# A graph transformer block on one core: how duplicate edges are found, where they are scattered, and who adds a bias

## The chip, the cores and the metric

The kernel runs on one core of one Trainium2 chip. The metric is the device time of one execution in microseconds; three executions of the kernel before took 398.28, 398.99 and 399.96 us, median 398.99 us. The engines are PE (TensorE), DVE (VectorE), ACT (ScalarE), POOL (GpSimd) and SP (SyncE, which here only issues DMAs).

## The reference, cut to what matters

```python
def _build_mask(edge_index, edge_type, edge_type_weights, dtype):
    src, dst = (edge_index[0], edge_index[1])
    w = jax.nn.softplus(edge_type_weights)
    mask = jnp.full((N, N), -jnp.inf, dtype=dtype)
    mask = mask.at[src, dst].set(w[edge_type - 1])
    diag = jnp.diagonal(mask)
    mask = mask.at[idx, idx].set(jnp.where(jnp.isneginf(diag), w[3], diag))
...
q, k, v = x @ wq.T + bq, x @ wk.T + bk, x @ wv.T + bv
q2, k2, v2 = ...                    # a second projection of each, 16 heads of 64
attn = softmax(q2 @ k2.T / 8 + mask)
x = x + (attn @ v2) @ wo.T + bo     # on layernorm(x)
x = x + ffn(layernorm(x))           # silu gate, two gelu layers of 512, out
```

N is 384 nodes, E is 12288 edges, the features are 1024 wide. Among edges with the same (src, dst) the last in the list sets the mask cell. Everything is float32; the kernel reaches it by splitting each operand into a high and a low float32r part and adding three products.

## The kernel before, in words

The 72 weight units of 128x1024 stream from HBM into a ring of four (`stage`), are split by ACT (`w_hi`, L493) and DVE (`w_lo`, L690; L774 for the first ones, L457 on POOL during attention) and multiplied by PE. In order of time there are: the first layer norm and its transposes; the projections V, inner V, Q and K (units 0 to 31, L1105 and L1119); attention, two heads at a time (L1186 scores, L1199 transposes, L1209 weighted sum); the output projection (L1119), the second layer norm, and the feed-forward part (L1320, L1355). The order on each engine is written out by hand and held by semaphores.

The mask is made beside the projections. An edge has a code, 384 src + dst. POOL scatters the edges' values into a table in HBM, 128 edges (a tile) per indirect DMA, 96 of them (L444). The order in which the cells of one DMA land is not fixed, and neither is that of DMAs in flight together, so no two edges of the same cell may be in one window of tiles. DVE therefore compares each edge's code with those that come after it within the window (L794) and sends an edge that has a later duplicate to a spare cell (`keep` L801, `locate` L807). It does so for three tiles per unit, once per weight unit, in `compare(u)`, u = 0 to 31.

Before the change there are two tables (the first half and the second half of the list) and a window of two tiles: tile t goes to table t % 2, a scatter waits for the one four before it (`scattered[t % FLYING]`), and the comparison is 256 columns wide. The comparison needs the codes along the free dimension, the same in all 128 partitions (`rows`). For that DVE makes the codes in natural order (L754, L757), ACT writes them to HBM (L510), and SP reads them back as broadcasts to all partitions (L324, L336, L338), in groups of up to 2x896 columns, two buffers. The codes as columns (`ecode`) are made by POOL (L420 to L433). `later` is a 0/1 pattern that keeps the later edges alone.

Behind the last scatter POOL waits for all of them and reads the tables back (L448 to L452), the first 128 nodes first. DVE lays table 1 over table 0 (`lay_over`: `present` L951, a predicated copy L956), puts the missing diagonal cells in (L959, L962) and gives the first masked scores (L890), which PE and ACT wait for.

The bias bo of the output projection is loaded as a broadcast by SP (L346) and added to `xs` by POOL (L476, three times 128x1024) between its last work of attention and the feed-forward units. DVE's `residual` (L985) waits for it (`xbo`), and so does SP at L381, which has the load of w3_s and of the weight units 60 to 63 (L385) behind that wait.

## Time and profile before

| | us |
|---|---|
| median of three runs | 398.99 |
| the profiled execution, its own time | 401.59 |
| span of the profiled execution | 399.9 |
| PE busy | 360.9 |
| DVE busy | 292.2 |
| ACT busy | 207.8 |
| POOL busy | 202.3 |
| POOL in the 96 scatters (L444) | 107.1 |
| mean granted TensorE clock | 0.953 |

The profile is one execution; its span is what the engines' records cover, its own time is 1.7 us longer. The busy time of an engine tells how much it did, not whether anything waited for it; for that there are the waits (who sat idle until whom), the chain that ended last, and the timeline. A wait for several semaphores is put down to the one that, by the records, came last. A DMA_INDIRECT row on POOL is the time in which POOL issues one scatter; the data lands later. Of the DMA queues, SP's moved 53.53 MB and POOL's 1.24 MB. The slices of the page are 10 us each; PE is busy at 9 tenths or more in nearly all slices from 30 to 170 us, at 0 in the one from 170, at 5 in the one from 180.

### The profile page before, as it was taken

To read this page: it belongs to the slowest core of one execution; us is meant where nothing else is said; L and a number is where in the kernel's file an instruction comes from. 1 tells how busy PE (TensorE), PEld (TensorE's weight loads), DVE (VectorE), ACT (ScalarE), POOL (GpSimd) and SP (SyncE) were. 2 spreads that over 40 slices of the span, in tenths; PEclk is the share of its full clock that TensorE was granted. 3 is DMA by queue.
4 is the path that set the end of the run, shared out by engine and by line. 5 is a ranking of instruction groups with operands and counts; after the bars stand their busy time and mean duration, and the time that the engine had idled before them with its cause. 6 is when DMAs were issued, how large, how long until landed. Compare 5 with 4: busy or idle time off the path is not lost.

```text
span 399.9 us, 6103 instructions
## 1 busy us (share of the span) xinstructions
PE 360.9 (90%) x1934; PEld 330.8 (83%) x1934; DVE 292.2 (73%) x772; ACT 207.8 (52%) x366; POOL 202.3 (51%) x165
## 2 busy tenths in 40 slices
PE   7779999999999999805999999999899978999896
PEld 6679988889999999804998898898777856899774
DVE  4878789777776775408497797887875998787737
ACT  3935353333434334303588788788865733754540
POOL 6235576677777777750234333432440900899300
PEclk9889999999999999955999999999999999799899
DMA  7499769854646455631131342333344075250004
GB/s 244 192 318 242 211 124 299 247 181 126 223 134 200 143 159 158 179 84 41 48 97 55 93 136 63 92 111 88 93 140 177 2 224 195 64 174 30 0 2 157
DMA packets 20780, 55.42 MB, mean 139 GB/s; under 512 B 5616, under 2 KB 6800, under 8 KB 20752
## 3 DMA queue, kind: packets, MB, share of 16 engines
q1 hardware_dynamic: 16624, 53.53, 42.5%
q0 software_dynamic: 3424, 1.24, 1.5%
q10 hardware_dynamic: 704, 0.30, 0.3%
q8 instruction: 16, 0.26, 0.2%
q14 instruction: 12, 0.10, 0.1%
HBM read 49.05 MB, written 2.85 MB: 130 GB/s over the span
## 4 chain that ended last, share of the span: by engine, by line
PE 28%; DVE 17%; DMA 17%; POOL 16%; issue 14%; ACT 5%; DVEq 1%; ACTq 0%; POOLq 0%
POOL table L444 13%; DMA table<-evalue,cell 12%; PE bank L1320 9%; PE bank L1105 9%; DVE prob L890 3%; PE bank L1355 3%; PE bank L1209 3%; POOL xs L476 3%; PE bank L1186 2%; PE bank L1199 2%; DMA rows<-codes 2%; DVE stats L699 2%; ACT q L577 1%; DVE k_lo L870 1%; ACT prob L583 1%
## 5 line engine op out<-in xcount | busy, mean ns | idle before, releaser
L444 POOL DMA_INDIRECT table<-evalue,cell x96 | 107.1, 1115 | 53.9 <-issue 22.9
L457 POOL TENSOR_TENSOR w_lo<-stage,w_hi 128x1024 fp32r<-128x1024 f32 x14 | 33.5, 2396 | 74.6 <-ACT w_hi L493 74.6
L493 ACT ACTIVATE w_hi<-stage 128x1024 fp32r<-128x1024 f32 x56 | 58.9, 1054 | 19.8 <-PE bank L1119 17.8
L1105 PE MATMUL bank<-xt_hi,w_hi 128*128 128x384 f32 x184 | 62.3, 339 | 2.2 <-DVE w_lo L774 2.2
L1105 PE MATMUL bank<-xt_hi,w_lo 128*128 128x384 f32 x184 | 62.2, 338 | 0.0
L1105 PE MATMUL bank<-xt_lo,w_hi 128*128 128x384 f32 x184 | 62.0, 337 | 0.0
L690 DVE TENSOR_TENSOR w_lo<-stage,w_hi 128x1024 fp32r<-128x1024 f32 x39 | 49.8, 1278 | 5.3 <-ACT w_hi L493 5.2
L539 ACT ACTIVATE qk_hi<-bank,col 128x384 f32 (+1 forms) x24 | 13.9, 581 | 62.8 <-PE bank L1105 62.8
L1105 PE MATMUL bank<-qk_hi,w_lo 128*128 128x384 f32 x128 | 44.3, 346 | 0.0
L1105 PE MATMUL bank<-qk_hi,w_hi 128*128 128x384 f32 x128 | 44.2, 345 | 0.0
L1105 PE MATMUL bank<-qk_lo,w_hi 128*128 128x384 f32 x128 | 43.7, 341 | 0.0
L583 ACT ACTIVATE prob<-prob,negmax 128x384 f32<-128x384 f32 x48 | 29.2, 610 | 27.7 <-DVE negmax L890 27.5
L794 DVE SCALAR_TENSOR_TENSOR junk<-rows,ecode,later 128x256 bf16<-128x256 f32 (+1 forms) x96 | 41.3, 479 | 1.5 <-DMA rows<-codes 1.5
L906 DVE TENSOR_TENSOR pt_lo<-bank,pt_hi 128x384 fp32r<-128x384 f32 x48 | 24.4, 548 | 21.0 <-ACT pt_hi L589 21.0
L1105 PEld LDWEIGHTS bank<-xt_hi,w_hi 128*128 128x128 f32 x184 | 35.1, 191 | 2.5 <-DVE w_lo L774 2.5
L1105 PEld LDWEIGHTS bank<-xt_lo,w_hi 128*128 128x128 f32 x184 | 35.1, 191 | 0.0
L1105 PEld LDWEIGHTS bank<-xt_hi,w_lo 128*128 128x128 f32 x184 | 35.0, 190 | 0.0
L811 DVE SCALAR_TENSOR_TENSOR qk_lo<-bank,col,qk_hi 128x384 fp32r<-128x384 f32 x24 | 14.8, 618 | 24.2 <-ACT qk_hi L539 24.2
L1186 PE MATMUL bank<-k_hi,q 128*128 128x384 f32 x48 | 17.4, 362 | 16.4 <-DVE negmax L890 16.3
L890 DVE CUSTOM_DVE_ANT_0 prob<-bank,mask 128x384 f32<-128x384 f32 x48 | 24.7, 546 | 0.7 <-DVE mask L962 0.7
L1105 PEld LDWEIGHTS bank<-qk_hi,w_lo 128*128 128x128 f32 x128 | 24.8, 193 | 0.0
L1105 PEld LDWEIGHTS bank<-qk_hi,w_hi 128*128 128x128 f32 x128 | 24.7, 193 | 0.0
(153 smaller groups left out, 844.2 us busy)
## 6 DMA issues: line engine op xcount, KB each, us to landing
stage<-in_weights SPq DMA_DIRECT2D x64, 512.0 KB, 4.1
rows<-codes SPq DMA_DIRECT2D x6, 896.0 KB, 7.2
stage_b<-in_weights SPq DMA_DIRECT2D x8, 512.0 KB, 6.5
xs<-in_x SPq DMA_DIRECT2D x3, 512.0 KB, 4.7
table<-evalue,cell POOLq DMA_INDIRECT x96, 3.9
k_hi<-k_hi SPq DMA_DIRECT2D x8, 192.0 KB, 4.3
k_lo<-k_lo SPq DMA_DIRECT2D x8, 192.0 KB, 4.8
out<-yt SPq DMA_DIRECT2D x6, 256.0 KB, 2.0
```

The costliest lines, as they stand in the source:

```text
L444: pool.indirect_dma_start(out=table, out_offset=bass.IndirectOffsetOnAxis(ap=cell[:, t:t + 1], axis=0), in_=evalue[:, t:t + 1], in_offset= ...
L457: pool.tensor_tensor(w_lo[:, slot], stage[:, slot], f32(w_hi[:, slot]), ALU.subtract).then_inc(lo_ready, 1)
L493: nc.scalar.activation(w_hi[:, slot], stage[:, slot], ACT.Copy).then_inc(hi_ready, 1)
L583: nc.scalar.activation(prob[:, hh, s], prob[:, hh, s], ACT.Exp, scale=-1.0, bias=negmax[:, hh, s:s + 1], accum_out=psums[:, hh, s:s + 1]). ...
L690: nc.vector.tensor_tensor(w_lo[:, slot], stage[:, slot], f32(w_hi[:, slot]), ALU.subtract).then_inc(lo_ready, 1)
L794: nc.vector.scalar_tensor_tensor(out=junk[:, d, 0:w], in0=rows[:, g % 2, table_of, lo:lo + w], scalar=ecode[:, t:t + 1], in1=later[:, 0:w] ...
L811: nc.vector.scalar_tensor_tensor(out=qk_lo[:, tile], in0=bank[uu][:, 0:NODES], scalar=col[:, bass.ds(bias, 1)], in1=f32(qk_hi[:, tile]), o ...
L890: nc.vector.tensor_tensor_reduce(prob[:, hh, s], bank[2 + s][:, 0:NODES], mask8[:, s], -SCALE, 3e38, ALU.add, ALU.min, negmax[:, hh, s:s + ...
L906: nc.vector.tensor_tensor(pt_lo[:, m], bank[PROB_BANKS[hh][m]][:, 0:NODES], f32(pt_hi[:, m]), ALU.subtract).then_inc(pt_l, 1)
L1105: last = nc.tensor.matmul(dst[:, 0:NODES], wp[:, slot, w], ap[:, a0 + k], start=n == 0, stop=n == last_n)
L1186: last = nc.tensor.matmul(bank[2 + s][:, 0:NODES], q2[:, j % 2, h % 2, s * P:(s + 1) * P], k2[:, j % 2, h % 2], start=n == 0, stop=n == 1)
L1320: last = nc.tensor.matmul(dst[:, 0:NODES], hi[:, u % RING, columns(k)], acts[m][:, a0 + k], start=k == 0 and m == 0, stop=k == kt - 1 and ...
```

## The change

The codes along the free dimension are no longer sent through HBM. The host lays out src and dst of the tiles four times, turned by 0, 32, 64 and 96 partitions (`edge_turns`, 128x2x384, in place of `src_dst` and `edge_cols`); ACT loads them and the types apart. POOL makes all 384 code columns of them. For each unit DVE takes 12 code columns (3 tiles in 4 turns), each repeated 32 times, and transposes them in blocks of 32x32 (`turn_codes`), which gives each partition the 4x32 = 128 codes of its own tile, in an order that is turned by its quadrant; `later` is built to match, by four memsets and four selects on POOL. The comparison is with the own tile alone, 128 columns in place of 256. The table is fourfold: tile t goes to table t % 4, still waiting for the scatter four before it, so that one table has one scatter in flight. SP fills four tables in place of two and POOL reads back four, DVE lays three over the first.

SP's broadcasts of codes, its wait for them at the start, ACT's write of them and DVE's two instructions for them are gone. `first_split_lo(1)` stands ahead of the first comparison, where it stood behind it. The bias is added to `xs` in SBUF by three accumulating DMAs that POOL issues behind the read-back of the tables; the three additions on POOL, the load of bo, and SP's wait ahead of the load of w3_s are gone.

```diff
-TABLES = 2
-PART = EDGES // TABLES
-WINDOW = 2
-FLYING = TABLES * WINDOW
-GROUP = 6
-GROUP_COLS = (GROUP + WINDOW - 1) * P
-FIRST_COLS = (WINDOW + 1) * P
+TABLES = 4
+TURNS = P // 32
...
-                    if g == 0 and uu == 0:
-                        sp.dma_start(rows[:, 0, :, FIRST_COLS:GROUP_COLS],
-                                     code_parts[:, FIRST_COLS:GROUP_COLS].partition_broadcast(P)).then_inc(rows_in[0], 16)
-                    if uu == 2 and g + 1 < PART // (GROUP * P):
-                        if g:
-                            sp.wait_ge(cmp_done, TABLES * GROUP * g)
-                        load_rows(g + 1)
             sp.dma_start(col[:], cols).then_inc(cols_in, 16)
-            sp.wait_ge(codes_out, 16)
-            def load_rows(g):
-                width = min(GROUP_COLS, PART - GROUP * P * g)
-                sp.dma_start(rows[:, g % 2, :, 0:width], rows_of(g)).then_inc(rows_in[g % 2], 16)
-            sp.dma_start(rows[:, 0, :, 0:FIRST_COLS], code_parts[:, 0:FIRST_COLS].partition_broadcast(P)).then_inc(rows_first, 16)
             sp.dma_start(stage[:, AHEAD], weights[AHEAD]).then_inc(w_in[AHEAD], 16)
-            sp.wait_ge(consts, 5)
+            sp.wait_ge(consts, 4)
             for t in range(TABLES):
                 sp.dma_start(table_nat[:, t], mask8[:]).then_inc(table_in, 16)
...
-            sp.dma_start(rowvec[:], bo.partition_broadcast(P)).then_inc(bo_in, 16)
...
-            sp.wait_ge(xbo, NT)
...
+            for r in range(TURNS):
+                if r:
+                    pool.wait_ge(later_set, r)
+                pool.memset(later[0:P - 32 * r, r], 1.0).then_inc(later_set, 1)
+            for q in range(TURNS):
+                pool.wait_ge(later_set, TURNS + q)
+                own_turn = later[32 * q:32 * q + 32, 0]
+                pool.affine_select(out=own_turn, in_=own_turn, compare_op=ALU.is_gt, fill=0.0, base=0,
+                                   pattern=[[1, 32]], channel_multiplier=-1).then_inc(later_set, 1)
+            pool.wait_ge(later_set, 2 * TURNS)
+            pool.wait_ge(turns_in, 16)
+            pool.tensor_copy(turns[:], turns_i[:]).then_inc(e_ready, 1)
...
+            pool.tensor_scalar(codes[:], turns[:, 0], float(NODES), None, ALU.mult).then_inc(e_ready, 1)
+            pool.wait_ge(types_in, 16)
+            pool.tensor_copy(types[:], types_i[:]).then_inc(e_ready, 1)
+            pool.wait_ge(e_ready, 5)
+            pool.tensor_tensor(codes[:], codes[:], turns[:, 1], ALU.add).then_inc(e_ready, 1)
...
-                if t >= FLYING:
-                    pool.wait_ge(scattered[t % FLYING], 16 * (t // FLYING))
+                if t >= TABLES:
+                    pool.wait_ge(scattered[t % TABLES], 16 * (t // TABLES))
                 pool.indirect_dma_start(out=table, out_offset=bass.IndirectOffsetOnAxis(ap=cell[:, t:t + 1], axis=0),
-                                        in_=evalue[:, t:t + 1], in_offset=None).then_inc(scattered[t % FLYING], 16)
+                                        in_=evalue[:, t:t + 1], in_offset=None).then_inc(scattered[t % TABLES], 16)
             for landed in scattered:
-                pool.wait_ge(landed, 16 * (ETILES // FLYING))
+                pool.wait_ge(landed, 16 * (ETILES // TABLES))
             pool.dma_start(mask8[:, 0], table_nat[:, 0, 0]).then_inc(mask_in[0], 16)
-            pool.dma_start(over[:, :, 0], table_nat[:, 1:TABLES, 0]).then_inc(mask_in[0], 16)
+            pool.dma_start(over[:, :, 0], table_nat[:, 1:3, 0]).then_inc(mask_in[0], 16)
+            pool.dma_start(over_last[:, 0], table_nat[:, 3, 0]).then_inc(mask_in[0], 16)
             pool.dma_start(mask8[:, 1:NT], table_nat[:, 0, 1:NT]).then_inc(mask_in[1], 16)
             for t in range(1, TABLES):
-                pool.dma_start(over[:, t - 1, 1:NT], table_nat[:, t, 1:NT]).then_inc(mask_in[1], 16)
+                pool.dma_start(over_of(t)[:, 1:NT], table_nat[:, t, 1:NT]).then_inc(mask_in[1], 16)
+            pool.wait_ge(normed, 4)
+            pool.wait_ge(normed_2, 2)
+            for n in range(NT):
+                pool.dma_start(xs[:, n], bo.partition_broadcast(P), accum_op=ALU.add).then_inc(xbo, 16)
...
-            pool.wait_ge(bo_in, 16)
-            for s in range(NT):
-                pool.wait_ge(normed, 2 * s + 2) if s < 2 else pool.wait_ge(normed_2, 2)
-                pool.tensor_tensor(xs[:, s], xs[:, s], rowvec[:], ALU.add).then_inc(xbo, 1)
...
-            act.dma_start(nat_i[:], src_dst.rearrange("t p f -> p t f")).then_inc(nat_in, 16)
-            act.dma_start(ecol_i[:], edge_cols).then_inc(ecol_in, 16)
+            act.dma_start(turns_i[:], edge_turns).then_inc(turns_in, 16)
+            act.dma_start(types_i[:], edge_types).then_inc(types_in, 16)
...
-                        act.wait_ge(code_nat, 1)
-                        act.dma_start(codes_nat, ncode[:]).then_inc(codes_out, 16)
...
-            nc.vector.tensor_copy(nat_f[:], nat_i[:]).then_inc(nat_ready, 1)
-            nc.vector.scalar_tensor_tensor(out=ncode[:], in0=nat_f[:, 0], scalar=float(NODES), in1=nat_f[:, 1],
-                                           op0=ALU.mult, op1=ALU.add).then_inc(code_nat, 1)
...
+            def turn_codes(u):
+                slots = slice(PER_UNIT * TURNS * u, PER_UNIT * TURNS * (u + 1))
+                nc.vector.transpose(out=rows[:, u % 2], in_=codes[:, slots].unsqueeze(2).to_broadcast([P, PER_UNIT * TURNS, 32])
+                                    ).then_inc(rows_ready, 1)
             def compare(u):
+                dve.wait_ge(rows_ready, u + 1)
                 for d in range(PER_UNIT):
                     t = PER_UNIT * u + d
-                    table_of, tile = t % TABLES, t // TABLES
-                    g, lo = tile // GROUP, P * (tile % GROUP)
-                    if t == 0:
-                        dve.wait_ge(rows_first, 16)
-                    if table_of == 0 and tile % GROUP == (0 if g else 2):
-                        dve.wait_ge(rows_in[g % 2], 16 * (g // 2 + 1))
-                    w = min(WINDOW * P, PART - P * tile)
                     nc.vector.scalar_tensor_tensor(
-                        out=junk[:, d, 0:w], in0=rows[:, g % 2, table_of, lo:lo + w], scalar=ecode[:, t:t + 1],
-                        in1=later[:, 0:w], op0=ALU.is_equal, op1=ALU.mult, accum_out=cnt[:, d:d + 1]).then_inc(cmp_done, 1)
+                        out=junk[:, d], in0=rows[:, u % 2, TURNS * d:TURNS * (d + 1)], scalar=codes[:, TURNS * t:TURNS * t + 1],
+                        in1=later[:], op0=ALU.is_equal, op1=ALU.mult, accum_out=cnt[:, d:d + 1]).then_inc(cmp_done, 1)
+                if u + 1 < ETILES // PER_UNIT:
+                    turn_codes(u + 1)
...
-            dve.wait_ge(consts, 8)
-            dve.wait_ge(e_ready, 15)
+            first_split_lo(1)
+            dve.wait_ge(later_set, 2 * TURNS)
+            dve.wait_ge(e_ready, 16)
+            turn_codes(0)
             compare(0)
             keep(0)
-            first_split_lo(1)
             locate(0)
...
-                    nc.vector.tensor_scalar(present[:, t], over[:, t, s], -0.5 * ABSENT, None, ALU.is_gt).then_inc(found, 1)
+                    nc.vector.tensor_scalar(present[:, t], over_of(t + 1)[:, s], -0.5 * ABSENT, None, ALU.is_gt).then_inc(found, 1)
                 for t in range(TABLES - 1):
                     dve.wait_ge(found, (TABLES - 1) * s + t + 1)
                     if t:
                         dve.wait_ge(laid, (TABLES - 1) * s + t)
-                    nc.vector.copy_predicated(mask8[:, s], present[:, t], over[:, t, s]).then_inc(laid, 1)
+                    nc.vector.copy_predicated(mask8[:, s], present[:, t], over_of(t + 1)[:, s]).then_inc(laid, 1)
...
-            dve.wait_ge(mask_in[0], 32)
+            dve.wait_ge(mask_in[0], 48)
...
-            dve.wait_ge(xbo, NT)
+            dve.wait_ge(xbo, 16 * NT)
```

DVE at the start, from the eight splits of the transposed input (`xt_lo`) to the first cells, before:

```order
L741 TENSOR_TENSOR xt_lo<-bank,xt_hi 128x384 x8
L794 SCALAR_TENSOR_TENSOR junk,cnt<-rows,ecode,later 128x256 x3
L801 SCALAR_TENSOR_TENSOR kept<-cnt,eshift 128x3
L774 TENSOR_TENSOR w_lo<-stage,w_hi 128x1024
L807 TENSOR_TENSOR cell<-kept,spare 128x3
```

and after:

```order
L723 TENSOR_TENSOR xt_lo<-bank,xt_hi 128x384 x8
L751 TENSOR_TENSOR w_lo<-stage,w_hi 128x1024
L763 STREAM_TRANSPOSE rows<-codes 128x384
L771 SCALAR_TENSOR_TENSOR junk,cnt<-rows,codes,later 128x128 x3
L763 STREAM_TRANSPOSE rows<-codes 128x384
L780 SCALAR_TENSOR_TENSOR kept<-cnt,eshift 128x3
L786 TENSOR_TENSOR cell<-kept,spare 128x3
```

The split of weight unit 1 has moved ahead of the first comparison, and there is one transposition ahead of each three comparisons, that of the next unit behind them.

POOL from the scatters to its first work in attention, before:

```order
L444 DMA table<-evalue,cell 295424x1 x96
L448 DMA mask_58<-table 128x384
L449 DMA over<-table 128x384
L450 DMA mask_58<-table 128x2x384
L452 DMA over<-table 128x2x384
```

and after:

```order
L428 DMA table<-evalue,cell 590336x1 x96
L432 DMA mask_58<-table 128x384
L433 DMA over<-table 128x2x384
L434 DMA over_last<-table 128x384
L435 DMA mask_58<-table 128x2x384
L437 DMA over<-table 128x2x384 x2
L437 DMA over_last<-table 128x2x384
L442 DMA xs<-in_bo 128x1024 x3
```

Four loads of the tables have become seven, of twice the bytes in all, and the three additions of the bias to `xs` stand behind them as DMAs. DVE has, for each of the three node tiles, three `present` and three predicated copies in place of one each.

## Rows read from the trace of the kernel before

**Rows 1.** the page, chain that ended last, shares by line
```profile
POOL table L444 13%; DMA table<-evalue,cell 12%; PE bank L1320 9%; PE bank L1105 9%; DVE prob L890 3%; PE bank L1355 3%; PE bank L1209 3%; POOL xs L476 3%; PE bank L1186 2%; PE bank L1199 2%; DMA rows<-codes 2%; DVE stats L699 2%; ACT q L577 1%; DVE k_lo L870 1%; ACT prob L583 1%
```

**Rows 2.** waits of PE: us, times, longest us
```profile
PE bank L1186 <- DVE negmax L890: 16.3, 3, 13.1
...
PE bank L1105 <- DVE w_lo L774: 2.2, 1, 2.2
```

**Rows 3.** timeline of POOL: start us, us, operation [idle before <-releaser]
```profile
50.01 0.96 POOL L444 DMA_INDIRECT table<-evalue,cell  x1 [2.49 <-DVE cell L807]
...
75.95 1.94 POOL L444 DMA_INDIRECT table<-evalue,cell  x1 [2.30 <-DMA table<-evalue,cell]
...
136.15 1.25 POOL L444 DMA_INDIRECT table<-evalue,cell  x1 [0.30 <-issue]
...
172.83 0.96 POOL L444 DMA_INDIRECT table<-evalue,cell  x1 [0.30 <-issue]
```

**Rows 4.** timeline of DVE: the cells of units 4, 7 and 31
```profile
45.59 0.16 DVE L807 TENSOR_TENSOR cell<-kept,spare 128x3 int32<-128x3 f32 x1
...
58.01 0.16 DVE L807 TENSOR_TENSOR cell<-kept,spare 128x3 int32<-128x3 f32 x1
...
154.86 0.15 DVE L807 TENSOR_TENSOR cell<-kept,spare 128x3 int32<-128x3 f32 x1
```

**Rows 5.** SP's timeline, then the page's DMA issues: KB, us to landing
```profile
41.59 0.43 SPq L336 DMA_DIRECT2D rows<-codes  x1
...
69.28 0.43 SPq L336 DMA_DIRECT2D rows<-codes  x1
...
stage<-in_weights SPq DMA_DIRECT2D x64, 512.0 KB, 4.1
...
rows<-codes SPq DMA_DIRECT2D x6, 896.0 KB, 7.2
```

**Rows 6.** timeline of DVE, laying the second table over the first
```profile
178.97 0.36 DVE L951 TENSOR_SCALAR present<-over 128x384 int32<-128x384 f32 x1 [11.12 <-DMA over<-table]
...
181.84 0.36 DVE L951 TENSOR_SCALAR present<-over 128x384 int32<-128x384 f32 x1 [0.43 <-DMA over<-table]
...
182.24 0.59 DVE L956 COPY_PREDICATED mask<-present,over 128x384 f32<-128x384 int32 x1
...
186.07 0.56 DVE L890 CUSTOM_DVE_ANT_0 prob<-bank,mask 128x384 f32<-128x384 f32 x1 [0.22 <-DVE mask L962]
```

**Rows 7.** the page's GB/s per slice; POOL and DVE at the start
```profile
GB/s 244 192 318 242 211 124 299 247 181 126 223 134 200 143 159 158 179 84 41 48 97 55 93 136 63 92 111 88 93 140 177 2 224 195 64 174 30 0 2 157
...
11.12 1.69 POOL L433 TENSOR_SCALAR is_type<-place_of 128x96 f32<-128x96 f32 x4
...
20.55 0.48 DVE L794 SCALAR_TENSOR_TENSOR junk<-rows,ecode,later 128x256 bf16<-128x256 f32 x1 [1.54 <-DMA rows<-codes]
```

**Rows 8.** timeline of POOL, DVE and PE around the output projection
```profile
310.36 10.17 POOL L476 TENSOR_TENSOR xs<-xs,rowvec 128x1024 f32<-128x1024 f32 x3
...
310.35 4.58 DVE L690 TENSOR_TENSOR w_lo<-stage,w_hi 128x1024 fp32r<-128x1024 f32 x2 [1.61 <-ACT w_hi L493]
...
320.56 1.89 DVE L985 TENSOR_TENSOR xs<-bank,xs 128x512 f32<-128x512 f32 x3 [1.04 <-POOL xs L476]
...
324.28 1.21 DVE L690 TENSOR_TENSOR w_lo<-stage,w_hi 128x1024 fp32r<-128x1024 f32 x1
...
331.19 0.68 DVE L985 TENSOR_TENSOR xs<-bank,xs 128x512 f32<-128x512 f32 x1
...
307.38 0.40 PE L1119 MATMUL bank<-w_hi,xt_hi 128*128 128x512 f32 x1
...
323.52 0.39 PE L1119 MATMUL bank<-w_hi,xt_lo 128*128 128x512 f32 x1
...
325.54 0.50 PE L1119 MATMUL bank<-w_hi,xt_hi 128*128 128x512 f32 x1 [1.64 <-DVE w_lo L690]
```

**Rows 9.** timeline of DVE, a comparison of 128 columns
```profile
151.17 0.35 DVE L794 SCALAR_TENSOR_TENSOR junk<-rows,ecode,later 128x128 bf16<-128x128 f32 x1
```

81 lines of the change are left out of this document (35 added, 46 removed).

## The prediction, made before the changed kernel was run

> **What bounds the kernel now.** I read the chain that ended last first. Its largest parts are the scatters on POOL, 13% of the span, and their landing, 12% [rows 1]; PE's parts come behind them. So for a good part of the span the end is set by the table of edges and not by the products. Next the waits of PE: 16.3 us in three waits for DVE's first masked scores, 13.1 us of it in one [rows 2]. That is the whole of PE's large idle time, from 168.4 to 187 us. In the attention part and behind it PE's work starts from the moment the mask is there, so what happens before 168 us on PE counts only through the mask.
>
> Then the scatters themselves. A scatter occupies POOL 0.96 us and the next follows 0.30 us later, 1.26 us in all [rows 3]; 96 of them from the first cells on could end much earlier than 172.8 us. The cells of the last unit are ready at 154.9 us [rows 4], the last scatter is issued at 172.8 us: it is 18.0 us late, of which 2.5 us (two scatters) is its place in the unit. Where does the delay of 15.4 us come from? At 50.01 us POOL begins a scatter after 2.49 us of idle time put down to a cell, but unit 4's cells were there at 45.6 us [rows 3, 4]; it was the scatter four before, which landed late. SP had issued a broadcast of codes at 41.59 us, and such a broadcast takes 7.2 us to land where a weight unit takes 4.1 [rows 5]. The same again at 75.95 us, 2.30 us of idle time and an issue of 1.94 us, behind the broadcast of 69.28 us [rows 3, 5]. By unit 10 the delay is there, and it stays: the scatter at 136.15 us takes 1.25 us because it starts inside one of DVE's splits of 1.21 us [rows 8], and once per unit this holds POOL to DVE's own rhythm of three scatters in (154.86 - 58.01)/24 = 4.04 us [rows 3, 4]. POOL doesn't catch up.
>
> Last, the output projection. POOL adds the bias in three additions, 10.17 us, from 310.36 us on, and beside them two of DVE's splits take 4.58 us, where the one at 324.28 us takes 1.21 [rows 8]. DVE's residual waits for POOL until 320.56 us, and PE then waits 1.64 us for a split that stands behind it [rows 8].
>
> **The change part by part.**
>
> The start. DVE waits 1.54 us for the codes until 20.55 us and compares for 1.4 us before the split that PE waits 2.2 us for [rows 2, 7]. With the split first, that wait goes: PE's unit 1 could begin 2.2 us sooner. Against it the edge data that ACT loads grows by some 200 KB beside the loads of x, at 244 GB/s [rows 7] 0.8 us on the first layer norm. I take -1.5 us for PE and for all cells that follow it, with -0.3 and -3 as the ends (the second if PE's clock, which falls after that wait, no longer does). POOL's preparation ends at 12.8 us now [rows 7]; 384 columns in place of 96 in three instructions and eight small ones more add 2 to 4 us, and DVE asks for it at 21 us: nothing, by 4 us of cover. Four tables are filled in place of two, 1.2 MB more, but SP no longer waits for the codes before it and issues them some 9 us earlier: nothing, or up to 2 us on the first scatter, which the gap behind the third takes up.
>
> The comparisons. Per unit of three tiles three comparisons of 256 columns (0.48 us each [rows 7], 0.40 apart) become three of 128 (0.35 us [rows 9], 0.27 apart): 1.2 to 0.8 us. One transposition of 384 columns is added. No row shows one; the nearest are instructions of 384 columns, 0.36 and 0.59 us [rows 6]. I take 0.45 us, so a unit costs DVE what it did, 1.25 us. The upper end is 2 us, six of the shorter row; DVE would then need 0.8 + 2.0 for the codes, 1.2 for the split of the weights and some 0.6 for that of the projection, 4.6 us a unit in place of 4.04, and over 24 units the cells would come up to 13 us later.
>
> The Trainium skill, "VectorE: DVE Perf Modes", section "The three transpose paths", gives 311 ns for 128x128 bf16 in such blocks; an estimate from it for three times the columns is 0.6 to 0.9 us. That would take 0.2 to 0.5 us a unit out of DVE's idle time of about 1 us a unit and change no sum.
>
> The scatters. With no broadcasts the waits behind them go. The delay grows to about 2 us by unit 3, before the first late landing, and I let it be 4.5 us at the end: 2.0, some 1.5 in the stretch from unit 8 on, where cells come faster than POOL scatters, and 1 for late landings behind weight units. The last scatter then leaves at 154.86 - 1.5 + 4.5 + 2.5 = 160.4 us, 12.4 us earlier than 172.83. Ends: a delay of 1 (16 us earlier), and of 9 (8 us).
>
> The read-back. Twice the bytes. The second part, 768 KB, landed between 178.97 and 181.84 us [rows 6], 0.27 MB per us. For the first node tile 0.39 MB more is 1.4 us; in all 1.18 MB more is 4.4 us, to 186.2 us. Lay-over: per node tile two more `present` (0.33 us apart) and two more predicated copies (0.62 us apart) [rows 6], 1.9 us; the second tile begins with the last landing, so its 1.9 and the third's 1.9 come on top of 4.4: +8.2 us. The issues of three more loads (0.6 to 0.7 us each, beside the data) hide. If the data flows faster, DVE's own chain over the three tiles sets the end, +5.7 and 0.9 of the first loads, 6.6 us; with 0.2 MB per us it is +10.8. I take +7.8.
>
> By the Trainium skill, "DMA: Bandwidth & Descriptors", section "Anatomy of one DMA", a transfer issued by POOL takes 2.0 us plus its bytes at 436 GB/s, so 1.18 MB more would be an estimated 2.7 us, and the sum about 1.5 us lower. The rows here show 270 GB/s with this layout, and I keep them.
>
> Together the mask comes 12.4 - 7.8 = 4.6 us earlier, and PE with it; the front's 1.5 us is in that number and doesn't count again.
>
> The bias. DVE's two splits from 310.35 us and the next would take 1.14 us each and the check 1.2: done at 315.0 in place of 319.5 us. The residual then waits for PE's third tile: PE issues 72 products from 307.38 to 323.52 us [rows 8], one per 0.227 us, and the 36th ends at 315.6 us. So DVE's run of 10.6 us from 320.56 to 331.19 us [rows 8] begins 5.6 us earlier and ends at 325.6 us, and PE doesn't wait for its split: it finishes the first tile of the second half 12 products behind 323.9 us, 326.7 us. That decides now, in place of 331.19: -4.5 us for the second layer norm, and DVE's three tiles at 3.0 us each keep just behind PE's. The weights 60 to 63, which SP loads behind the same wait, come earlier by more than this. The accumulating DMAs, 1.5 MB read and added, have from the read-back to 315 us, over 120 us: nothing. Ends: -3.5 (DVE's chain slips), -5.5.
>
> **The sum.** 401.59 - 4.6 - 4.5 = 392.5 us for an execution like the profiled one, a span of 390.8. The median lies 2.6 us under the profiled execution, so I say 389.9 for it, rounded to 390.
>
> **The rivals.**
>
> A, the forecast, 385.5 to 394.5: as above. For it: each late landing follows a broadcast.
>
> B, the scatters keep up with the cells. The halved comparisons leave POOL free earlier, it escapes the lock with DVE's split, and the delay is 1 us; the front gives 3 us. The last scatter at 155.4 us; -17.4 + 7 - 4.5 = -14.9: 384. Against it: the split of 1.2 us, which POOL's 1.25 us row shows, stays. The Trainium skill, "SBUF — State Buffer", section "Who interferes with whom", says that a DVE instruction with two SBUF inputs holds off a GpSimd instruction that reads SBUF; the comparisons are such, the transposition is not, which speaks for B.
>
> C, slower. The delay is POOL's own and not the broadcasts': with 0.96 to 1.25 us a scatter and 4.04 a unit it comes back behind weight loads alone, and only the front's 1.5 us is won. The fourfold read-back then stands fully on the path: -1.5 + 7.8 (to 10.8) - 4.5 = +1.8 to +4.8: 401 to 404. It decides from a delay of about 13 us on; at 9 us it is still a gain of 4.6. Against it: the idle times before 50.01 and 75.95 us.
>
> D, the transposition is slow (2 us). The last cell comes 10 us later, PE with it: the mask 5 us later than now: -4.5 + 5 = about 399.5.
>
> **How the numbers follow.** A 0.67, B 0.18, C 0.06, D 0.09. The range that leaves out 2 in 10 runs from 384 to 396: it takes in half of B and the delays of up to 9 us; A's own is 385.5 to 394.5. What a measurement of this kernel can tell from no change is about 0.5%, 2 us. Faster by more than that: A, B and a little of D, 0.88; within it 0.06; slower 0.06.
>
> **What would show it.** POOL's timeline: no idle over 1 us before a scatter after 40 us, and the last scatter at 158 to 163 us. PE's wait for the first masked scores: about 15 us again, since PE arrives 1.5 us sooner and the mask 4.6. DVE: the third node tile's scores 21 us behind the last scatter, where it is 13.2 now [rows 3, 6]. A transposition of 0.4 to 0.6 us. Behind attention: splits of 1.2 us with no addition on POOL, the first residual of the second half 19.3 us behind the first of PE's products there in place of 23.8. It would be wrong if late landings stay without broadcasts, if the tables are read at another rate, or if the cells come later.

## The result, and the profile after

| | before | after |
|---|---|---|
| median (lowest to highest) of 8 runs each, us | 398.98 (397.25 to 400.62) | 395.36 (393.16 to 396.11) |
| ratio, 95% interval | | 0.9933 (0.9905 to 0.9961) |
| the profiled execution, its own time | 401.59 | 395.12 |
| span of the profiled execution | 399.9 | 393.4 |
| last cells (DVE) / last scatter (POOL) | 154.86 / 172.83 | 151.77 / 159.25 |
| third masked score, and behind the last scatter | 186.07, 13.2 | 184.39, 25.1 |
| from the third masked score to the end of the span | 213.8 | 209.0 |

By the medians the change makes the kernel 3.6 us faster, by the ratio 2.7 us (1.6 to 3.8); 9 us were forecast. A ratio here and below is of the runs within 1.5% of the fastest of their kernel, which leaves out three of before_four (the median of the rest is 403.55), five of keys_late (396.68), one of codes_back (399.41), and in some comparisons one or two of the kernel before. The chain that ended last, by line, and the waits of PE (engine, line, what was waited for: us, times, longest us) of the changed kernel:

```profile
DMA table<-evalue,cell 16%; POOL table L428 11%; PE bank L1300 9%; PE bank L1099 6%; DVE prob L870 4%; PE bank L1189 3%; PE bank L1085 3%; PE bank L1335 3%; DMA over_last<-table 3%; DMA stage<-in_weights 2%; PE bank L1166 2%; PE bank L1179 2%; ACT q L559 1%; ACT prob L565 1%; DVE k_lo L850 1%
...
PE bank L1166 <- DVE negmax L870: 17.7, 3, 10.6
```

The scatters still take over a quarter of the chain, as in [rows 1], and a new entry stands behind them, the landing of `over_last`. PE's wait for the first masked scores did not shrink: 17.7 us in place of 16.3 [rows 2]. The wait for `w_lo` at the start is gone from the list.

The start. DVE's timeline of the changed kernel (start us, duration us, operation, [idle before <-releaser]), split first, then transposition and comparison:

```profile
19.59 1.22 DVE L751 TENSOR_TENSOR w_lo<-stage,w_hi 128x1024 fp32r<-128x1024 f32 x1
20.72 0.58 DVE L763 STREAM_TRANSPOSE rows<-codes 128x384 f32<-128x384 f32 x1
21.33 0.35 DVE L771 SCALAR_TENSOR_TENSOR junk<-rows,codes,later 128x128 bf16<-128x128 f32 x1
...
22.87 0.16 DVE L786 TENSOR_TENSOR cell<-kept,spare 128x3 int32<-128x3 f32 x1
```

A transposition of 384 columns takes 0.58 us, and DVE waits for no codes (1.54 us in [rows 7]). PE's granted clock from 25 to 30 us is 1.00 where it was 0.73 before. The end of the scatters, POOL's timeline, and the page's median from issue to landing:

```profile
159.25 0.95 POOL L428 DMA_INDIRECT table<-evalue,cell  x1 [0.31 <-issue]
162.26 0.59 POOL L432 DMA_DIRECT2D mask<-table  x1 [2.06 <-DMA table<-evalue,cell]
...
166.25 0.74 POOL L437 DMA_DIRECT2D over_last<-table  x1
...
table<-evalue,cell POOLq DMA_INDIRECT x96, 3.0
```

The last scatter leaves 13.6 us earlier than in [rows 3]. Behind 40 us no scatter has more than 1 us of idle time before it; in the kernel before five have. But then DVE's timeline, with the two landings and the third masked score:

```profile
171.46 0.77 DVE L931 TENSOR_SCALAR present<-over 128x384 int32<-128x384 f32 x2 [6.70 <-DMA over_last<-table]
...
176.58 0.63 DVE L931 TENSOR_SCALAR present<-over 128x384 int32<-128x384 f32 x2 [0.76 <-DMA over_last<-table]
...
177.39 1.27 DVE L936 COPY_PREDICATED mask<-present,over 128x384 f32<-128x384 int32 x2
...
184.39 0.56 DVE L870 CUSTOM_DVE_ANT_0 prob<-bank,mask 128x384 f32<-128x384 f32 x1 [0.23 <-DVE mask L942]
```

The first part of the tables landed 12.2 us behind the last scatter and the second 17.3; in [rows 6] it was 6.1 and 9.0. So 11.9 of the 13.6 us are given back between the last scatter and the third score. What else moves in that time is in SP's timeline, and how fast in the view by windows (busy us of PE, PEld, DVE, ACT, POOL, granted clock, DMA share, GB/s):

```profile
158.14 4.50 SPq L330 DMA_DIRECT2D stage<-in_weights  x2
164.11 0.47 SPq L324 DMA_DIRECT2D k_hi<-k_hi  x1
164.79 0.47 SPq L326 DMA_DIRECT2D k_lo<-k_lo  x1
...
165.00:167.50 2.50, 0.34 (x2) 0.01 (x1) 0.00 (x0) 0.00 (x0) 2.50 (x4) 1.00 0.79 176
167.50:170.00 2.50, 0.00 (x0) 0.00 (x0) 0.00 (x0) 0.00 (x0) 2.21 (x3) 0.79 1.02 274
170.00:172.50 2.50, 0.00 (x0) 0.00 (x0) 1.00 (x4) 0.00 (x0) 0.00 (x0) 0.50 1.04 243
```

From 167.5 to 172.5 us the DMA engines are busy all the time (shares of 1.02 and 1.04). A weight unit (the second of the row at 158.14, issued at about 162.3) and two key copies were issued while the read-back ran; the key copies belong to PE's progress, which did not move with the scatters.

The tail, DVE's timeline:

```profile
308.38 2.36 DVE L672 TENSOR_TENSOR w_lo<-stage,w_hi 128x1024 fp32r<-128x1024 f32 x2 [1.61 <-ACT w_hi L477]
...
313.05 1.88 DVE L965 TENSOR_TENSOR xs<-bank,xs 128x512 f32<-128x512 f32 x3
...
324.69 0.69 DVE L965 TENSOR_TENSOR xs<-bank,xs 128x512 f32<-128x512 f32 x1 [0.94 <-PE bank L1099]
```

Two splits take 2.36 us where they took 4.58 beside POOL's additions, and the residual follows with no wait [rows 8].

### The profile page after: what moved, and what is told of

The parts are those of the page before. It is cut to its first block, busy times and chain, and to the rows that moved or that the text cites. A ratio compares the mean times of both kernels' runs of the same rounds, so it can differ in the third digit from the quotient of the medians.

```text
span 393.4 us, 6154 instructions
## 1 busy us (share of the span) xinstructions
PE 356.5 (91%) x1934; PEld 328.3 (83%) x1934; DVE 294.4 (75%) x814; ACT 207.7 (53%) x366; POOL 197.2 (50%) x176
## 4 chain that ended last, share of the span: by engine, by line
PE 29%; DMA 21%; DVE 18%; issue 12%; POOL 12%; ACT 6%; DVEq 1%; SPq 0%; ACTq 0%; POOLq 0%
DMA table<-evalue,cell 16%; POOL table L428 11%; PE bank L1300 9%; PE bank L1099 6%; DVE prob L870 4%; PE bank L1189 3%; PE bank L1085 3%; PE bank L1335 3%; DMA over_last<-table 3%; DMA stage<-in_weights 2%; PE bank L1166 2%; PE bank L1179 2%; ACT q L559 1%; ACT prob L565 1%; DVE k_lo L850 1%
## 5 line engine op out<-in xcount | busy, mean ns | idle before, releaser
L428 POOL DMA_INDIRECT table<-evalue,cell x96 | 104.3, 1087 | 41.9 <-issue 24.1
L477 ACT ACTIVATE w_hi<-stage 128x1024 fp32r<-128x1024 f32 x56 | 59.0, 1055 | 19.3 <-PE bank L1099 17.8
L1085 PE MATMUL bank<-xt_hi,w_hi 128*128 128x384 f32 x184 | 61.5, 334 | 0.0
L672 DVE TENSOR_TENSOR w_lo<-stage,w_hi 128x1024 fp32r<-128x1024 f32 x39 | 46.5, 1194 | 4.9 <-ACT w_hi L477 4.9
L1166 PE MATMUL bank<-k_hi,q 128*128 128x384 f32 x48 | 17.4, 362 | 17.9 <-DVE negmax L870 17.7
L771 DVE SCALAR_TENSOR_TENSOR junk<-rows,codes,later 128x128 bf16<-128x128 f32 x96 | 28.6, 348 | 0.0
L466 POOL TENSOR_TENSOR w_lo_b<-stage_b,w_hi_b 128x1024 fp32r<-128x1024 f32 x5 | 12.5, 2519 | 26.3 <-DVE xn L717 26.3
L1166 PEld LDWEIGHTS bank<-k_hi,q 128*128 128x128 f32 x48 | 9.3, 194 | 19.5 <-issue 11.4
## 6 DMA issues: line engine op xcount, KB each, us to landing
xs<-in_bo POOLq DMA_DIRECT2D x3, 512.0 KB, 14.1
```

What stands on the lines that cost most here:

```text
L428: pool.indirect_dma_start(out=table, out_offset=bass.IndirectOffsetOnAxis(ap=cell[:, t:t + 1], axis=0), in_=evalue[:, t:t + 1], in_offset= ...
L477: nc.scalar.activation(w_hi[:, slot], stage[:, slot], ACT.Copy).then_inc(hi_ready, 1)
L672: nc.vector.tensor_tensor(w_lo[:, slot], stage[:, slot], f32(w_hi[:, slot]), ALU.subtract).then_inc(lo_ready, 1)
L771: nc.vector.scalar_tensor_tensor(out=junk[:, d], in0=rows[:, u % 2, TURNS * d:TURNS * (d + 1)], scalar=codes[:, TURNS * t:TURNS * t + 1], ...
L1085: last = nc.tensor.matmul(dst[:, 0:NODES], wp[:, slot, w], ap[:, a0 + k], start=n == 0, stop=n == last_n)
L1166: last = nc.tensor.matmul(bank[2 + s][:, 0:NODES], q2[:, j % 2, h % 2, s * P:(s + 1) * P], k2[:, j % 2, h % 2], start=n == 0, stop=n == 1)
```

## The experiments

In every profile the end is the sum of three stretches that can be read apart: the last scatter, from there to the third masked score, and from there to the end of the span. "Delay" is the last scatter less the last cells less 2.5 us.

| kernel | last cells | last scatter | delay | third score behind | to the end | own time | median of its runs | ratio to before |
|---|---|---|---|---|---|---|---|---|
| before | 154.86 | 172.83 | 15.5 | 13.2 | 213.8 | 401.59 | 398.98 | |
| before_again | 154.72 | 172.68 | 15.5 | 13.1 | 213.5 | 401.08 | | |
| before_third | 154.54 | 172.49 | 15.5 | 13.2 | 214.4 | 401.80 | | |
| after | 151.77 | 159.25 | 5.0 | 25.1 | 209.0 | 395.12 | 395.36 | 0.9933 |
| bias_only | 153.11 | 169.81 | 14.2 | 13.6 | 208.5 | 393.65 | 393.94 | 0.9895 |
| half_read | 153.12 | 160.59 | 5.0 | 17.0 | 209.6 | 388.93 | 388.53 | 0.9757 |
| bias_late | 152.56 | 160.04 | 5.0 | 24.9 | 208.6 | 395.24 | 395.42 | 0.9933 |
| three_tables | 151.82 | 169.97 | 15.6 | 17.7 | 208.7 | 398.15 | 395.92 | 0.9959 |
| three_flying | 152.43 | 166.67 | 11.7 | 21.2 | 209.2 | 398.80 | 397.94 | 0.9989 |
| keys_late | 152.34 | 159.82 | 5.0 | 21.3 | 215.2 | 398.09 | 397.54 | 0.9948 |
| zero_tables | 152.40 | 159.88 | 5.0 | 23.3 | 208.6 | 393.41 | 393.26 | 0.9871 |
| broadcasts_back | 151.73 | 161.81 | 7.6 | 23.2 | 209.1 | 395.85 | 395.34 | 0.9935 |
| codes_back | 152.35 | 167.85 | 13.0 | 20.8 | 209.0 | 399.41 | 400.13 | 1.0005 |
| codes_wide | 152.29 | 163.99 | 9.2 | 21.8 | 209.3 | 396.70 | 399.13 | 0.9990 |
| wide_compare | 152.93 | 164.57 | 9.1 | 22.2 | 208.4 | 396.96 | 396.70 | 0.9922 |
| before_four | 153.45 | 173.93 | 18.0 | 12.9 | 213.7 | 402.33 | 405.23 | 1.0098 |
| before_four_narrow | 154.48 | 171.16 | 14.2 | 13.4 | 214.3 | 400.53 | 397.76 | 0.9962 |
| loads_late | 152.36 | 159.84 | 5.0 | 23.2 | 208.7 | 393.56 | 393.11 | 0.9877 |
| best | 151.85 | 157.36 | 3.0 | 22.4 | 208.9 | 390.46 | 391.11 | 0.9829 |
| best_keys | 152.22 | 159.70 | 5.0 | 19.1 | 208.6 | 389.18 | 389.14 | 0.9738 |

Medians are of runs on different chips; the kernel before itself had medians from 397.6 to 400.1 beside them, so the ratio is what compares. The columns from "last cells" to "own time" are of one profiled execution each. How far such a reading can be trusted the table shows too: eight kernels share the scatter path of the changed kernel (after, half_read, bias_late, keys_late, zero_tables, loads_late, best, best_keys), and seven of them have a delay of 5.0 us and one of 3.0; the kernel before has 15.5 three times. The last stretch is 213.5 to 214.4 us without the accumulating bias DMAs and 208.4 to 209.6 with them, in every kernel but one.

### Is the bias worth 4.5 us? bias_only

```diff
 (kernel before, cut)
-            sp.dma_start(rowvec[:], bo.partition_broadcast(P)).then_inc(bo_in, 16)
...
-            sp.wait_ge(xbo, NT)
...
+            for n in range(NT):
+                pool.dma_start(xs[:, n], bo.partition_broadcast(P), accum_op=ALU.add).then_inc(xbo, 16)
...
-                pool.tensor_tensor(xs[:, s], xs[:, s], rowvec[:], ALU.add).then_inc(xbo, 1)
```

> The kernel before with the accumulating bias DMAs alone: the three POOL additions and the load of the broadcast bias are gone, the four DMAs are issued behind the read-back of the tables. The profile after has 140.3 us between the third masked score and the second layer norm where before has 145.1, so theory S (the bias part is worth its 4.5 to 4.8 us in every execution) expects 393.9 to 394.5 in the comparison, as far as the whole change came (395.4) or 1 us further: rows, four tables and read-back together then bring nothing or cost 1 us. Theory T (all parts shrink outside the profile alike) expects 396 to 397. In the trace both expect the last scatter at 172 to 173 and the third score 13 us behind it, as before.

The bias DMAs are three, not four (NT is 3). Measured: 393.94 us against 398.43, ratio 0.9895 (0.9833 to 0.9957); in the table 208.5 for the last stretch. The last scatter left at 169.81 and not at 172 to 173. POOL and DVE:

```profile
169.81 0.96 POOL L441 DMA_INDIRECT table<-evalue,cell  x1 [0.30 <-issue]
...
183.42 0.56 DVE L885 CUSTOM_DVE_ANT_0 prob<-bank,mask 128x384 f32<-128x384 f32 x1 [0.22 <-DVE mask L957]
```

The small part of the change brings all that the whole change brings. The rest (rows, four tables, read-back) brings nothing that these runs can tell from zero: a ratio of 0.9933 (0.9905 to 0.9961) with it, 0.9895 (0.9833 to 0.9957) without. In this execution the third score stands at 183.42, before the changed kernel's 184.39.

### Where do the 13.6 us of the scatters go? half_read, bias_late, keys_late

half_read leaves tables 2 and 3, and with them half of the edges, out of the read-back and the lay-over (cut):

```diff
-            for t in range(1, TABLES):
+            for t in range(1, 2):
                 pool.dma_start(over_of(t)[:, 1:NT], table_nat[:, t, 1:NT]).then_inc(mask_in[1], 16)
```

> The changed kernel with four tables scattered to, of which only the first two are read back and laid over each other (the edges in the last two are left out of the mask). It takes away half of the read-back's bytes and two thirds of the lay-over. In the changed kernel the third tile's scores stood 25.1 us behind the last scatter, in the one before 13.2. Theory R (the read-back costs what it reads and lays): back to 13 to 15 us, a gain of 10 to 12 us on the changed kernel: 384 to 386 us. Theory C (what runs beside the read-back sets its rate, the bias DMAs and the copies of the keys): 16 to 18 us behind the last scatter, 388 us.

```profile
168.97 0.36 DVE L930 TENSOR_SCALAR present<-over 128x384 int32<-128x384 f32 x1 [2.86 <-DMA over<-table]
...
173.33 0.36 DVE L930 TENSOR_SCALAR present<-over 128x384 int32<-128x384 f32 x1 [1.92 <-DMA over<-table]
...
177.56 0.56 DVE L869 CUSTOM_DVE_ANT_0 prob<-bank,mask 128x384 f32<-128x384 f32 x1 [0.22 <-DVE mask L941]
```

388.53 us, 0.9757 (0.9716 to 0.9798). With half the bytes the third score is 8.1 us nearer to the last scatter (17.0). But with the same bytes the kernel before needs 13.2 [rows 3, 6]: 3.8 us come from something other than the tables themselves. That is theory C, but which of the neighbours it is this run can't say.

bias_late holds the three accumulating DMAs until three scores are masked (`pool.wait_ge(masked, NT)` ahead of them).

> The changed kernel with the three accumulating DMAs of the bias issued only when DVE has made its three masked scores of head 0. Theory C: some 0.8 MB of the bias moved beside the second part of the read-back, 3 us at 0.25 MB per us; the third tile's scores stand 22 us behind the last scatter and the time is 392 to 393 us. Theory R: nothing of the bias is served before the tables, which were issued first: 25 us and 395.4 us.

395.42 us, 0.9933 (0.9901 to 0.9966), third score 24.9 behind. The first part landed 10.3 us behind the last scatter (12.2 before), the second 17.1: the bias DMAs are not what delays the third score, as theory R said of them.

keys_late holds the weight loads and the second pair of key copies (issued behind `load(9, 1)`) too:

```diff
             load(8, 1)
-            load(8, 2)
-            load(8, 3)
             copy_keys(0, 0)
+            sp.wait_ge(masked, NT)
+            load(8, 2)
+            load(8, 3)
             load(9, 0)
```

> The changed kernel with the bias DMAs, the second pair of key copies and the loads of the stages behind the first two all held until three scores are masked, so that nothing but the read-back moves between the last scatter and the third score. Theory F1 (3.7 us of the lateness come from transfers beside the read-back: with two tables read back the third score stands 17.0 behind the last scatter, in the kernel before 13.2 with the same bytes) expects the third score 21 to 22 behind the last scatter in place of 25.1 and 24.9, the second part landed near 14 in place of 17, and a time of 391.5 to 393 if the late loads hold nothing up. Theory F2 (the fourfold read-back fills the DMA engines by itself, the neighbours only share in it) expects 24 to 25 and 395.4. A held load that is late for a split would show as a wait of POOL or PE on it behind 185.

Its timeline of DVE and the second of PE's waits:

```profile
167.60 0.77 DVE L933 TENSOR_SCALAR present<-over 128x384 int32<-128x384 f32 x2 [2.28 <-DMA over_last<-table]
...
173.32 0.63 DVE L933 TENSOR_SCALAR present<-over 128x384 int32<-128x384 f32 x2 [1.35 <-DMA over_last<-table]
...
PE bank L1168 <- DMA k_lo<-k_lo: 4.3, 1, 4.3
```

Theory F1: with nothing beside the read-back the parts land 7.8 and 13.5 us behind the last scatter and the third score 21.3, in place of 12.2, 17.3 and 25.1. In kernels whose last scatter is so late that the neighbours are gone by then, the same four tables take about as much: 21.2 in three_flying, 20.8 in codes_back. The time does not follow (397.5 us, its runs reach from 391.8 to 399.1, and the profiled one is among the long ones), because what was held then comes late: four loads of 512 KB and the key copies are issued together at 181.7 to 184 us and PE waits 4.3 us for `k_lo`.

### A transfer fewer under way, a table fewer: three_flying, three_tables

```diff
 (three_flying; three_tables has TABLES = 3 and two loads fewer)
-                if t >= TABLES:
-                    pool.wait_ge(scattered[t % TABLES], 16 * (t // TABLES))
+                if t >= 3:
+                    pool.wait_ge(scattered[(t - 3) % TABLES], 16 * ((t - 3) // TABLES + 1))
```

> The changed kernel with one wait altered: scatter t waits for scatter t-3, so that three are under way as before, while four tables are still filled, read back and laid over. Both theories expect in the trace what the kernel with three tables had: waits on a landing of about 15 us, the last scatter at 169 to 171 (159.3 in the changed kernel), and the read-back behind it with nothing beside it. The third score then stands 21 to 23 behind the last scatter (17.7 with three tables, 25.1 in the changed kernel), at 191 to 193, and the profiled execution is 7 to 8 us above the changed kernel's, near 402.5. Theory Q (an execution without the profiler waits less on landings, so that part of the scatters' gain exists only under the profiler) expects the comparison's median 2 to 3 us below the profiled execution, 399.5 to 400.5; its rival (no such gap) 402 or more.

The words "as before" in it are wrong: the kernel before had four scatters under way as well, two per table. The last scatter, expected at 169 to 171, left at 166.67, and the profiled execution, expected near 402.5, took 398.80. As an experiment it gives the price of the fourth scatter under way: the last one 7.4 us later, and the third score 3.5 us later, since the read-back then no longer meets the weight load and the key copies (21.2 behind). The median is 397.94, 0.9989 (0.996 to 1.0018), and 0.9 us below its profiled execution, not 2 to 3; neither theory Q nor its rival (402 or more) came.

> The changed kernel with three tables in place of four, one scatter in flight for each, so three in all; three quarters of the bytes, two tables laid over the first in place of three. Theory R: the read-back 0.59 MB shorter, 2.5 to 3 us, and 0.95 us less of lay-over on each of the tiles behind it, 2 us: 391 us. It costs if a scatter must wait for the landing of the one three before it: three of them take 4.04 us and a landing 3.0 us in the middle, so only late ones; a rival is that these waits come back once per weight load, 0.5 us each, the delay goes from 4 to 10 us or more, and the time is 397 us or more.

395.92 us, 0.9959 (0.992 to 0.9997): a table fewer to read back (17.7 behind) against a last scatter 10.7 us later comes out where the changed kernel does (0.9933), as far as these runs can tell; the 391 us of theory R did not come.

### What was the delay of 15.5 us? broadcasts_back, before_four, before_four_narrow, wide_compare, codes_back, codes_wide

The prediction put it down to landings held up by SP's broadcasts.

```diff
 (broadcasts_back, changed kernel, cut)
+                    if uu == 2 and g < 7:
+                        sp.dma_start(fill[:, g % 2], x_in[0:2, 0:896].partition_broadcast(P)).then_inc(fill_in, 16)
```

> The changed kernel with seven broadcasts of 917 KB put back on SP's queue, where the kernel before loaded its rows of codes; here they fill memory that nobody reads. Four scatters are under way in both kernels, so this tells the two readings of the delay apart. Theory D (the broadcasts hold the landings up and POOL then stays locked to the split) expects waits on landings of 11 to 14 us, a delay of 11 to 15 us, the last scatter at 166 to 170 (159.3 in the changed kernel, 169.8 to 172.8 in the kernel before) and, since the read-back behind it takes 21 and not 25 us, a time 3 to 5 us above the changed kernel's, 398.5 to 400. Theory E (two tables with two scatters on each land later than four tables with one each, whatever else moves) expects the delay at 4 to 6 and 395.5 to 396.5.

Neither: a delay of 7.6 us and the changed kernel's time, 0.9935 (0.9911 to 0.9959). No scatter behind 40 us has more than 1 us of idle time before it. So either the broadcasts were not the cause or these are not the same broadcasts.

```diff
 (before_four, kernel before, cut; before_four_narrow has WINDOW = 1)
-TABLES = 2
+TABLES = 4
+READ = 2
 PART = EDGES // TABLES
 WINDOW = 2
-FLYING = TABLES * WINDOW
-GROUP = 6
+FLYING = 4
+GROUP = 3
```

> The kernel before with the edges split over four tables in place of two, so that four scatters are under way as before, but each into a table of its own; comparisons stay 256 columns wide, codes still come by broadcasts (1.0 MB in place of 0.9 per group). Only two of the four tables are read back and laid over, so that the read-back is that of before. Theory J (two scatters under way into one table land late) expects a landing of 3.0 us in the middle (3.9 to 4.0 in the kernel before, 3.0 in the changed one), delays of 1 to 2 us in units 3 to 7 (2.0 to 8.6 before), a delay of 6 to 9 us at the end and the last scatter at 163 to 167. Theory K (the wide comparisons hold POOL and its descriptors) expects 3.9 us, 14 to 15.5 us, 172 to 173, and the time of the kernel before.

> The same with comparisons of 128 columns, as the changed kernel has them; with the broadcasts still there and no transposition. Theory J expects what before_four shows within 1 to 2 us. Theory K expects the delay to fall here and not in before_four, to 6 to 8 us as in the changed kernel with broadcasts (7.6), and the last scatter at 163 to 165.

```profile
table<-evalue,cell POOLq DMA_INDIRECT x96, 4.0
```

That is before_four's median landing: 4.0 us with one scatter per table, as with two, and a delay of 18.0 us. Theory J falls, by the delay above all: the median landing alone says little, as it is 3.9 us in best_keys, whose delay is 5.0. With comparisons of 128 columns (before_four_narrow) the delay is 14.2, 3.8 us less, where theory K expected 6 to 8: it falls too. The ratios are 1.0098 (1.0052 to 1.0144) and 0.9962 (0.9922 to 1.0001). But the width is not all that differs between the two, since with a window of one tile the broadcasts shrink from 1024 to 768 KB. In both kernels half of the edges are missing from the mask, and the first scatter waits for the filling of four tables (28.6 and 29.4 us in place of 25.5).

wide_compare gives the changed kernel the old width (in1 is zero in the added half; cut):

```diff
-                        out=junk[:, d], in0=rows[:, u % 2, TURNS * d:TURNS * (d + 1)], ...
-                        in1=later[:], ...
+                        out=junk[:, d], in0=rows[:, u % 2, lo:lo + 2 * TURNS], ...
+                        in1=later[:, TURNS - TURNS * (d // 2):][:, 0:2 * TURNS], ...
```

> The changed kernel with comparisons of 256 columns, the second half against a mask of zeros, so that the result is the same and DVE works 0.13 us longer on each of the three. Theory J expects the landing to stay at 3.0 us, the delay at 5 to 6.5 and the time within 1 us of the changed kernel's. Theory K expects the landing at 3.9, delays that grow in units 3 to 7 (1.0 in the changed kernel), 11 to 15 us at the end, the last scatter at 166 to 170 and 398 to 400.

The delay is 9.1 us, 4.1 more, with landings of 2.8 us; neither theory gave that. POOL's scatters between 60 and 80 us, first of the changed kernel, then of wide_compare (us busy, mean ns of one, idle before):

```profile
L428 POOL DMA_INDIRECT table<-evalue,cell x15 | 15.1, 1007 | 5.3 <-issue 4.3 <-DMA table<-evalue,cell 1.1
```

```profile
L428 POOL DMA_INDIRECT table<-evalue,cell x14 | 18.4, 1318 | 4.3 <-issue 4.3
```

A scatter takes 1.32 us there in place of 1.01, and no wait is involved. In this stretch the cells come faster than POOL scatters: from unit 7 to unit 14 the delay grows from 1.2 to 6.3 us in the changed kernel and from 1.7 to 10.0 in wide_compare. The Trainium skill, "SBUF — State Buffer", section "Who interferes with whom", says that a DVE instruction with two SBUF inputs contends with a GpSimd instruction that reads SBUF. The trace of this pair agrees in direction, 1.01 against 1.32 us. That this is the reason is not shown: before_four and before_four_narrow have 1.11 us (256 columns) and 1.19 us (128) in the same stretch, the other way round. So the width costs the changed kernel 4 us of delay; what it cost the kernel before is open.

Of the time nothing is seen: wide_compare has 396.7 us, 0.9922 (0.9883 to 0.996), the changed kernel 0.9933. In the profiles, of 5.3 us at the last scatter 2.4 are left at the third score, as the read-back meets less (22.2 behind), and the own times are 396.96 and 395.12.

codes_back repeats the broadcasts more faithfully: same size, but read from a tensor of the kernel's own in device memory like the table, another place of it each time (broadcasts_back read one place of the input x), and held for the comparisons as in the kernel before. A small copy at the start fills that tensor (cut):

```diff
+                        if g:
+                            sp.wait_ge(cmp_done, 12 * g)
+                        sp.dma_start(fill[:, g % 2, :, 0:w], code_parts[:, lo:lo + w].partition_broadcast(P)).then_inc(fill_in, 16)
```

> The changed kernel with seven broadcasts of up to 917 KB as the kernel before had them: read from a tensor in device memory of the same kind as the table, and held like there until the comparisons of twelve tiles per group are done, with the loads of weights queued behind them. Nobody reads what they bring. Theory M (the source or the instants of the broadcasts matter) expects a delay of 11 to 13 us and landings of 3.9 us in the middle. Theory N (only their bytes matter) expects 7.6 us and 3.0 again, as with the plain broadcasts.

> The same with comparisons of 256 columns as well. Theory M expects 15 to 17 us of delay, the old one. Theory N in its additive form expects 7.6 + 4.1 = 11.7 us; if both causes reinforce each other (a scatter held up by DVE finds its slot taken by a late landing), 13 to 16 us, and then the old delay is these two together.

POOL's timeline and the page's landing of the broadcasts in codes_back:

```profile
46.70 1.20 POOL L443 DMA_INDIRECT table<-evalue,cell  x1 [1.70 <-DMA table<-evalue,cell]
...
fill<-codes SPq DMA_DIRECT2D x6, 896.0 KB, 6.5
```

The late landing behind the broadcast of 39.3 us is back, three scatters behind 40 us have more than 1 us of idle time put down to a landing, the delay is 13.0 us, and the time is that of the kernel before: 1.0005 (0.9953 to 1.0057). Theory M. The seven instants differ by less than 0.8 us from those of broadcasts_back (26.3, 38.6, 55.2 us and on there, 26.9, 39.3, 55.9 here), so it is not the instants: broadcasts from the kernel's own tensor in device memory hold the scatters up, broadcasts of the same size from the input do so much less. Whether the kind of tensor or the place in it matters, and why, no run shows.

codes_wide adds comparisons of 256 columns to that. POOL's scatters between 60 and 80 us, codes_back, then codes_wide:

```profile
L443 POOL DMA_INDIRECT table<-evalue,cell x13 | 13.8, 1062 | 7.9 <-issue 2.7 <-DVE cell L803 2.6 <-DMA table<-evalue,cell 2.5
```

```profile
L443 POOL DMA_INDIRECT table<-evalue,cell x13 | 15.8, 1213 | 5.0 <-DMA table<-evalue,cell 2.5 <-issue 2.5
```

The scatters are longer here too, 1.21 us in place of 1.06. But the ratio is 0.999 (0.9953 to 1.0026), as in codes_back, and the delay in the profile is 9.2 us, where theory M expected 15 to 17 and theory N 11.7 or more. It is the delay of wide_compare (9.1) and about its own time (396.70 against 396.96), and only one scatter has more than 1 us of idle time before it: in this execution, the fastest of eight that reach to 400.0, the broadcasts cost next to nothing. So the broadcasts don't hold up every execution alike, and one profile of each kernel can't tell how the two causes add. The ratios, of several runs each, show that the broadcasts from device memory cost about 2.8 us with either width (1.0005 against 0.9935 from the input, 0.999 against 0.9922 without any), and for the width nothing that they can tell from zero.

### The profiled executions of before: before_again, before_third

> The kernel before once more, for one more profile. Theory P (the profiled execution was a late one): the delay of the last unit's scatters behind its cells, 15.4 us in the profile shown, varies from one execution to the next with what the broadcasts meet, and an execution near the median of 399 us shows it 2 to 3 us smaller. Theory Q (the gap of 2.6 us between that execution and the median lies elsewhere): the delay is 15 to 16 us again.

> The kernel before, profiled a third time. Its unprofiled runs lie between 395.3 and 401.8 us and its two profiled ones at 401.6 and 401.1, each with a delay of the last unit's scatters of 15.4 us; in all profiles so far the stretch from the third score to the end is constant. Theory V (the spread of this kernel's time is the spread of that delay) expects a time t with the last scatter near 172.8 - (401.6 - t). Theory W (the profiler itself makes this kernel's landings later) expects 401 to 402 and 172.7 again.

Three profiled executions of the kernel before took 401.59, 401.08 and 401.80 us, 2.6 to 4.2 above the medians beside them, with delays of 15.5 us; the unprofiled ones reached from 395.3 to 404.3. Theory Q's delay came, but P stays untested, as no execution near the median was profiled; between V and W the third profile, 401.80 us with the last scatter at 172.49, does not decide. The changed kernel's runs lie within 3.0 us, and its profiled one 0.2 below the median. That the profiler makes this kernel longer fits the three, but bias_only (0.3 below) and codes_back (0.7 below), which have such broadcasts, show no such gap, and other kernels with late landings were caught on either side: three_tables 2.2 above, before_four_narrow 2.8 above, codes_wide 2.4 below. This stays open.

### Getting the read-back out of the way: zero_tables, loads_late, best, best_keys

```diff
 (zero_tables, cut)
-                    nc.vector.tensor_scalar(present[:, t], over_of(t + 1)[:, s], -0.5 * ABSENT, None, ALU.is_gt)
-                    nc.vector.copy_predicated(mask8[:, s], present[:, t], over_of(t + 1)[:, s])
+                    nc.vector.copy_predicated(mask8[:, s], over_of(t + 1)[:, s].bitcast(I32), over_of(t + 1)[:, s])
+                sp.dma_start(table_nat[:, t], zeros[:] if t else mask8[:])
```

> The changed kernel with tables 1 to 3 filled with 0.0 in place of -1e30, so that the values themselves are the predicate and the three comparisons of each tile fall away: three predicated copies and the diagonal remain. The lay-over took 3.8 and 4.2 us a tile, of which three comparisons of about 0.37 each. Theory G (the lay-over stands on the path of the third score for the two tiles behind the second landing) expects 2.2 us less between the second landing and the third score, 7.8 becoming 5.6, and the median 2 to 2.5 us below the changed kernel's, near 393.2. Its rival H (the first masked score sets the start of the heads and the third is waited for elsewhere, so a lay-over is hidden by it) expects 1.1 or less.

393.26 us, 0.9871 (0.9819 to 0.9923): the third score 23.3 behind the last scatter in place of 25.1, as theory G said.

loads_late keeps keys_late's idea but lets go earlier, and leaves the keys alone; the bias DMAs are held as in bias_late (cut):

```diff
             copy_keys(0, 0)
+            copy_keys(1, 1)
+            sp.wait_ge(mask_in[1], 16 * TABLES)
+            load(8, 2)
+            load(8, 3)
             load(9, 0)
             load(9, 1)
-            copy_keys(1, 1)
```

> The changed kernel with the bias DMAs held until three scores are masked, as before in one run, and four loads of weights held until the read-back has landed (not until the scores are masked), the key copies not held at all. Theory F1 (the neighbours' transfers cost the read-back 3.8 us; in the run where all was held the third score stood 21.3 behind the last scatter, but key copies and loads came too late and cost 6 us behind it) expects 21.5 to 22.5 behind the last scatter, 208.5 to 209.6 from the third score to the end as in every kernel with the bias DMAs, and so 392 to 393. Theory F3 (the key copies are what stands in the way, the loads are not) expects 24 to 25 and 395.4. If the four loads are still too late, the stretch behind the third score grows above 210 and a wait on w_hi or k_lo shows behind 185.

393.11 us, 0.9877 (0.9844 to 0.9909), 23.2 behind and 208.7 to the end: about half of F1's gain, no loss behind it. Neither F1's 21.5 to 22.5 nor F3's 24 to 25 came; loads and key copies both have a part.

> The same with tables 1 to 3 filled with zeros, so that the values are the predicate and nine comparisons fall away. With theory F1 the third score stands 20 to 21 behind the last scatter, and the time is 390.5 to 391.5; if the two gains do not add (rival: DVE's lay-over is then no longer what follows the landing) it equals the better of the two alone, 392 to 393.

391.11 us, 0.9829 (0.9793 to 0.9864), where zero_tables and loads_late had 0.9871 and 0.9877: the gains add. The third score stands 22.4 behind and not 20 to 21, behind a last scatter that left 2.5 us earlier than theirs. best_keys moves `copy_keys(1, 1)` behind the wait as well:

> The version with zero-filled tables and held loads, and the second pair of key copies (2 times 192 KB, issued at 164 us beside the second part of the read-back) held until the read-back has landed too, ahead of the four loads. Theory F1 (every neighbour of the read-back costs it time) expects the second part 13.5 to 14.5 us behind the last scatter in place of 16.5, the third score 2 to 3 us earlier, 208.5 to 209.6 from there to the end, and 388.3 to 389.3. Its rival (the read-back keeps its pace and the key copies only wait their turn) expects 391.1. If the copies come too late for the third head, PE waits for k_lo behind 180 and the stretch to the end grows above 210.

SP's and DVE's timelines:

```profile
172.84 0.46 SPq L328 DMA_DIRECT2D k_hi<-k_hi  x1
...
173.98 15.89 SPq L334 DMA_DIRECT2D stage<-in_weights  x5
...
167.41 1.21 DVE L941 COPY_PREDICATED mask<-over 128x384 f32<-128x384 int32 x2 [2.19 <-DMA over_last<-table]
...
172.84 1.21 DVE L941 COPY_PREDICATED mask<-over 128x384 f32<-128x384 int32 x2 [2.16 <-DMA over_last<-table]
...
178.77 0.56 DVE L878 CUSTOM_DVE_ANT_0 prob<-bank,mask 128x384 f32<-128x384 f32 x1 [0.22 <-DVE mask L948]
```

The parts land 7.7 and 13.1 us behind the last scatter, the third score stands 19.1 behind it, PE waits for no key copy, and the time is 389.14 us, 0.9738 (0.9697 to 0.9778): 10.5 us less than the kernel before by the ratio, three to four times the gain of the change as it was made. Against zero_tables, which lacks only the holds, the third score is 4.2 us nearer to the last scatter.

## Why the prediction was right or wrong

Of the 9 us that were forecast 3.6 came. Two terms failed: the read-back, by 4.1 us, and the step from the profiled execution to the median, by 2.8 us.

- The start: PE's wait went and the transposition does not slow the unit down (0.58 us; 0.45 assumed). The cells of unit 31 come 3.1 us earlier; 1.5 was taken and 3 was the end of the range, for the case that PE's clock no longer falls behind that wait, and from 25 to 30 us it doesn't (1.00, 0.73 before). In the kernels with the same start the cells come 1.7 to 3.1 us earlier.
- The scatters: delay 5.0 us (4.5), last scatter at 159.25 (160.4). The number was right, its parts were not, and that they add up is in part luck: the delay is 1.0 us at unit 3 (2.0 was taken), grows to 6.4 at unit 13 and settles at 3.75. The reason was half right. Broadcasts do hold the landings up (codes_back: 13.0 us and all of the gain gone), but the same bytes from another source cost 2.6 us, and comparisons of 256 columns cost the changed kernel 4.1 us of delay, a cause that the prediction named only beside rival B.
- The read-back, +7.8 us: this step failed. It measured +11.9. The prediction's 21.0 us behind the last scatter is what keys_late shows, 21.3, with nothing beside the read-back. What was left out is the company: the rows on which 0.27 MB per us rested [rows 6] come from a stretch in which SP's last load was long issued. With the scatters 13.6 us earlier and PE only 3 us, the read-back moved into the time of a weight load and two key copies, 3.8 us (keys_late; in part again in loads_late and best_keys). "Ask what a transfer will collide with once it starts earlier" was not asked.
- Beside that step stood the Trainium skill, "DMA: Bandwidth & Descriptors", section "Anatomy of one DMA", with an estimated 1.5 us less. The trace does not agree: with nothing beside the read-back the second part landed 9.0 us behind the last scatter in the kernel before [rows 3, 6] and 13.5 in keys_late, 4.5 us for 1.18 MB more, where the Trainium skill's figure gives an estimated 2.7 and the prediction's rows gave 4.4.
- The bias, -4.5 us: right, -4.8 in the profiles (213.8 to 209.0) and -4.5 in bias_only. The first residual of the second half came 19.3 us behind the first product (305.41 to 324.69 us), as said.
- The sum for a profiled execution, 392.5: measured 395.12, 2.6 above. It divides into -1.2 (last scatter), +4.1 (read-back), -0.3 (the rest).
- The step from the profiled execution to the median, -2.6 us: this failed too. The offset was the kernel before's and not a constant; the changed kernel's median is 0.2 above its profiled execution. That is +2.8 us, as much as all the rest, and 390.0 became 395.4. What makes the three profiled executions of the kernel before long stays open.
- The rivals: B did not happen (the delay is a constant 3.75 us from unit 15 to unit 29: the lock with DVE's split that was counted against it is there). Nor did C, which needed a delay of about 13 us without broadcasts, nor D (0.58 us a transposition). The outcome lies 0.9 us above the end of A's own range and inside the range that was given.

## What to carry to other kernels

Work that is moved forward takes its transfers with it: list what the DMA engines do at the new time, not at the old one, and hold back what nobody needs yet (here 4 us, by one wait on SP for the read-back and one on POOL ahead of the bias DMAs). Before a difference between one profiled execution and a median is carried over to another kernel, find out whether that difference belongs to the kernel; profiling the kernel before once more would not have told, as all three of its profiles agree. And test the small part of a change alone: here it was worth as much as the whole.

## What the runs showed of the hardware

- Broadcasts of 896 KB from the kernel's own tensor in device memory gave scatters late landings (delay 13.0 us in codes_back, ratio 1.0005); from an input tensor, at the same instants within 0.8 us, 7.6 us and 0.9935. Not in every execution: codes_wide, with the former, has the delay of the kernel without them (9.2 and 9.1 us).
- With comparisons of 256 in place of 128 columns, both operands in SBUF, the POOL scatters between 60 and 80 us took 1.32 us in place of 1.01 (wide_compare) and 1.21 in place of 1.06 (codes_wide); the pair before_four and before_four_narrow does not show it.
- An accumulating DMA of 512 KB with a broadcast source took 14.1 us to land beside the read-back (median of three, the page of the changed kernel) and cost the kernel nothing.
- Behind its wait for the mask, in which it is nearly idle, PE starts at a granted clock of 0.50, the lower of its two levels (1.2 GHz): its products take 0.52 us in place of 0.34 in keys_late until 187.35 us, 5.6 us behind the first at 181.75. The kernel before has 0.53 from 184 to 192 us.
